# Both attentions: the computing engines' loops over head groups and batches, written out

## The edit

On PE, ACT, DVE and POOL the loops of `groups` become Python loops: all 32 bodies of each attention stand in the instruction stream one after another, with constant wait counts and constant addresses. The increments that `settle` put behind waits go from these four engines in the attentions (13 places), and waits that in a loop stood for every step are left out only for the first one. SyncE's loops, which issue the transposes and loads, stay as they are. The instructions that compute are the same and in the same order.

```diff
@@ split_hi (ScalarE, weight halves of the next group)
             act.wait_ge(s_prep, PREP * (group + 1))
-            if not isinstance(group, int):
+            if group > 0:
                 act.wait_ge(s_y, 2 * B * (group - 1) + 2)
-            settle(act, s_passed)
...
@@ act_k, act_qk, act_v: the same two edits each
-            if not isinstance(a, int):
+            if a > 1:
                 act.wait_ge(s_kflip[tt], 16 * a - 16)
-            settle(act, s_passed)
...
@@ pool_norm
-            elif not isinstance(i, int):
+            elif i > 1:
                 pool.wait_ge(s_flip[h + 2], 16 * i - 16)
-            settle(pool, s_passed)
...
@@ groups
-            with eng.Fori(0, NG - 1) as hg:
-                with eng.Fori(0, LOOK) as b:
-                    body(hg * B + b + 1, b, hg % 2, b + 1, hg % 2, extra_look and (lambda n: extra_look(hg + 1, b, n)))
-                with eng.Fori(LOOK, SPLIT) as b:
-                    body(hg * B + b + 1, b, hg % 2, b + 1, hg % 2, None, None, hg + 1 if prepares else None)
-                with eng.Fori(SPLIT, SPLIT_END) as b:
-                    body(hg * B + b + 1, b, hg % 2, b + 1, hg % 2, extra_split and (lambda n: extra_split(hg + 1, b, n)))
-                if SPLIT_END < B - 1:
-                    with eng.Fori(SPLIT_END, B - 1) as b:
-                        body(hg * B + b + 1, b, hg % 2, b + 1, hg % 2, None)
+            for hg in range(NG - 1):
+                for b in range(B - 1):
+                    if b < LOOK:
+                        extra = extra_look and (lambda n: extra_look(hg + 1, b, n))
+                    elif SPLIT <= b < SPLIT_END:
+                        extra = extra_split and (lambda n: extra_split(hg + 1, b, n))
+                    else:
+                        extra = None
+                    body(hg * B + b + 1, b, hg % 2, b + 1, hg % 2, extra, None,
+                         hg + 1 if prepares and b == LOOK else None)
                 body(hg * B + B, B - 1, hg % 2, 0, (hg + 1) % 2, None, hg)
-            with eng.Fori(0, B - 1) as b:
+            for b in range(B - 1):
                 body((NG - 1) * B + b + 1, b, (NG - 1) % 2, b + 1, (NG - 1) % 2, None)
             body(NI, B - 1, (NG - 1) % 2, None, None, None)
```

More of the change, by code:

```diff
@@ L381, in attention @@
             any_valid = s.sb("any_valid", [P, B])
-        s_passed, s_passed_pool, s_passed_dve, s_now = (s.sem(n) for n in ("passed", "passed_pool", "passed_dve", "now"))
+        s_now = s.sem("now")
         s_passed_sp = s.sem("passed_sp")
@@ L903, in dve_bias @@
                 dve.wait_ge(s_exp, 4 * i + h - 1)
-                settle(dve, s_passed_dve)
                 for qt in range(ST):
@@ L1087, in pool_now @@
             pool.wait_ge(s_norm, 4 * i)
-            settle(pool, s_passed_pool)
             nc.gpsimd.tensor_copy(mask_now[:, :].unsqueeze(1), mask_add[:, ds(b, 1), :])
```

## The program it belongs to

```python
x = x + _L0_xattn_ref(_layernorm(x), ctx, Wq, Wk, Wv, Wo, gq, gk)
x = x + _L0_ffn_ref(_layernorm(x), ...)
x = x + _L1_xattn_ref(_layernorm(x), ctx, mask, Wq, Wk, Wv, Wo)
x = x + _L1_ffn_ref(_layernorm(x), ...)
# an attention (the first one also takes rmsnorm of q and k):
scores = jnp.einsum('bqhd,bkhd->bhqk', q, k) * scale
attn = jax.nn.softmax(scores, axis=-1)
out = jnp.einsum('bhqk,bkhd->bqhd', attn, v).reshape(B, Sq, H * D) @ Wo
```

## Baseline

| | us |
|---|---|
| median of 3 runs (lowest, highest) | 2258.14 (2256.45, 2260.02) |
| the profiled execution's own time | 2259.4 |
| its span in the trace | 2258.1 |
| PE busy (89%) | 2010.5 |
| DVE busy (68%) | 1539.5 |
| ACT busy (50%) | 1133.9 |
| POOL busy (34%) | 764.2 |
| DMA queue of instructions q8, q14 | 0.80 and 0.48 MB |
| DMA queue q1 (all data) | 151.73 MB, 29.6% of 16 engines |

### Its profile

How to read it: one execution, slowest core, us unless ns; L and a number is a source line. 1 busy time by engine, 2 the same in 40 slices (tenths; PEclk the granted TensorE clock), 3 DMA queues, 4 the chain that set the end, 5 groups by cost and what they waited for, 6 DMA issues and landing times. The chain is left out here.

```text
span 2258.1 us, 46055 instructions
## 1 busy us (share of the span) xinstructions
PE 2010.5 (89%) x11878; PEld 1160.2 (51%) x11878; DVE 1539.5 (68%) x3514; ACT 1133.9 (50%) x2345; POOL 764.2 (34%) x1398
## 2 busy tenths in 40 slices
PE   2799999999999943999589999999999898999999
PEld 1455555555555521444356666666666553444444
DVE  7687788778877767999768777677666886221221
ACT  4566555655655546777544444435444578211211
POOL 1465555645555532655223333323333010000000
PEclk9899999999999976999689999999999999999999
DMA  4434433433344362000033432432423441000000
GB/s 172 98 75 85 103 74 65 107 84 75 70 85 112 65 205 89 0 0 0 10 85 62 103 53 57 106 52 56 85 57 60 110 123 54 1 19 19 0 19 19
DMA packets 367979, 153.01 MB, mean 68 GB/s; under 512 B 341824, under 2 KB 343872, under 8 KB 366336
## 3 DMA queue, kind: packets, MB, share of 16 engines
q1 hardware_dynamic: 367728, 151.73, 29.6%
q10 hardware_dynamic: 144, 0.00, 0.0%
HBM read 63.58 MB, written 4.21 MB: 30 GB/s over the span
## 5 line engine op out<-in xcount | busy, mean ns | idle before, releaser
L761 ACT ACTIVATE l0x_probs<-l0x_score,l0x_bias,l0x_gain_q 128x256 f32<-128x256 f32 x256 | 142.2, 565 | 215.5 <-DVE l0x_bias L898 214.9
L761 ACT ACTIVATE l1x_probs<-l1x_masked,l1x_bias 128x256 f32<-128x256 f32 x256 | 127.9, 500 | 159.6 <-DVE l1x_halves L933 88.6
L75 PE MATMUL l1x_proj<-l_xT,l1x_W 128*128 (+1 forms) x1536 | 182.3, 275 | 3.9 <-DVEq L1198 2.8
L75 PE MATMUL l0x_proj<-l0x_W,all_cT 128*128 (+1 forms) x768 | 178.4, 382 | 2.8 <-DVEq L1198 2.8
L75 PE MATMUL l0x_out<-l0x_W,l0x_oT 128*128 (+1 forms) x768 | 177.5, 381 | 0.0
L1100 POOL TENSOR_SCALAR l1x_recip_up<-l1x_recip,l1x_mask_now 128x2 f32<-128x2 f32 x128 | 45.9, 358 | 387.7 <-DVE l1x_recip L914 295.6
L75 PE MATMUL l1x_out<-l1x_W,l1x_oT 128*128 (+1 forms) x768 | 172.0, 381 | 0.0
L75 PEld LDWEIGHTS l1x_proj<-l_xT,l1x_W 128*128 (+1 forms) x1536 | 151.3, 99 | 38.4 <-issue 6.0
L75 PE MATMUL l0x_proj<-l0x_W,l_xT 128*128 (+1 forms) x768 | 171.0, 379 | 0.0
L933 DVE SCALAR_TENSOR_TENSOR l0x_halves<-l0x_probs,l0x_recip_up,l0x_halves 128x256 f16<-128x256 f32 x256 | 112.9, 482 | 52.0 <-POOL l0x_halves L1105 49.4
L933 DVE SCALAR_TENSOR_TENSOR l1x_halves<-l1x_probs,l1x_recip_up,l1x_halves 128x256 f16<-128x256 f32 x256 | 115.8, 493 | 35.6 <-POOL l1x_halves L1105 35.5
(11 more groups left out here) (249 smaller groups left out, 4419.0 us busy)
## 6 DMA issues: line engine op xcount, KB each, us to landing
mid_stage<-in_gu_idxT SPq DMA_DIRECT2D x32, 344.0 KB, 4.8
mid_stage<-in_wq SPq DMA_DIRECT2D x8, 1024.0 KB, 5.5
mid_stage<-in_wo SPq DMA_DIRECT2D x8, 1024.0 KB, 8.5
mid_stage<-in_down_idxT SPq DMA_DIRECT2D x42, 128.0 KB, 2.6
all_x<-in_x SPq DMA_DIRECT2D x4, 1024.0 KB, 14.8
f0w_late<-in_out_wT SPq DMA_DIRECT2D x4, 1024.0 KB, 11.1
out_x<-all_x SPq DMA_DIRECT2D x16, 256.0 KB, 2.0
mid_stage<-in_gate_wT SPq DMA_DIRECT2D x3, 1024.0 KB, 5.1
```

The lines of the kernel that those rows point to most:

```text
L75: mm = pe.matmul(out, lhs(a, k), rhs(b, k), start=first and n == 0, stop=last and n == len(passes) - 1)
L761: ins = nc.scalar.activation(probs[:, h % 2, qt, :], src, ACT.Exp, bias=bias[:, h, qt:qt + 1], scale=gain_q[:, qt, h:h + 1] if rms else -1 ...
```

## Expected

The prediction took TensorE to bound both attentions; outer jumps (4 to 11 us) and dropped increments (2 to 3 us) summed to 6 to 14 us, taken as 8: 2258 - 8 = 2250 us, 8 times in 10 between 2235 and 2268.

## Timing with the edit

Faster: a run takes 1.5% less time than it did.

| | before | after |
|---|---|---|
| median, us (lowest, highest) | 2259.08 (2256.45, 2261.08) | 2225.56 (2224.5, 2227.33) |
| ratio after/before, 95% interval | | 0.9851 (0.9839 to 0.9863) |
| first attention, first to last matmul, us | 765.5 | 747.9 |
| second attention, first to last matmul, us | 630.1 | 615.9 |

The kernel is 33.5 us faster. 17.6 us of that lie in the first attention and 14.2 us in the second, by the starts of their matmuls in the two traces; all other stages together give under 2 us.

A forecast was written before the change was run, and what follows sets the result against it.

The forecast's parts named there:

- TensorE bounds both attentions, and only its waits can go: Both attentions: from 140 to 780 us TensorE waits 27.4 us for transposed keys, 9.0 us for transposed probabilities; only 36 us could go.
- TensorE's own jumps and register operations are worth nothing: On TensorE: no gap seen at the turn of an inner loop, so the 28 ordinary turns give almost nothing.
- Four jumps of the outer loop, 4 to 11 us: Two outer jumps per attention, where VectorE stood still 2.71 us at one: each priced at 1 to 2.7 us of TensorE's time.
- Part of a stall is taken up by slack, so 8 us of a sum of 6 to 14: Whole kernel: slack absorbs part of a stall, so 8 us is taken from the 6 to 14 us sum.
- Dropped increments shorten the chain to the keys by 0.05 to 0.1 us in 31 steps, 2 to 3 us in all: Chain through GpSimd, ScalarE, VectorE and two DMA transposes behind the 1.10 us key wait: dropped increments may save 2 to 3 us.
- Ordinary turns and register operations give almost nothing: Inner loops: no gap seen on TensorE or VectorE at a turn, so the 28 ordinary turns give almost nothing.
- The way to the other side: Longer code fetched by DMA stalls a critical engine in each of 64 steps: 35 us lost, 2285 us; slower by over 0.2%: 0.18.

## Afterwards

### Why the prediction was wrong: the direction held, the gain was four times the forecast

The forecast was 2250 us, 8 us faster, with a range from 2235 to 2268; the kernel took 2225.6 us, 33.5 us faster. The gain has two causes. Semaphore increments that GpSimd executed behind its waits had made its serial chain late: putting them back alone cost 14.8 us. VectorE's loops had made VectorE late, mostly at the turns of the outer loop: putting them back alone cost 21.3 us. The prediction had both, at 2 to 3 us and at 4 to 11 us. The two overlap, as their sum of 36.1 us is more than the whole gain. Point by point:

- *TensorE bounds both attentions, and only its waits can go.* This held in the first attention: all of its 17.6 us are in the waits for transposed keys (35.9 to 26.1 us) and transposed probabilities (19.7 to 11.3 us). In the second, 9.6 of 14.2 us are busy time, 602.9 to 593.3 us for the same matmuls; some of it is time at the lower clock behind a turn. The idle time read from the windows, 5 to 6 us in each earlier stretch, was 5.1 and 6.1 us in two of them and 2.5 in the third (1320 to 1460 us).
- *TensorE's own jumps and register operations are worth nothing.* This held: with TensorE alone written out the kernel took 2258.1 us against 2256.5 before; with all engines but TensorE written out it took 2225.7 us, all of the gain.
- *Four jumps of the outer loop, 4 to 11 us.* The mechanism was right, the term a little small: with the outer loop alone written out the kernel took 2244.5 us, 12.0 us less. In the trace before, VectorE alone stood still at the four turns, for 2.0, 2.3, 2.0 and 3.4 us in which its sequencer (the part that reads its instructions) executed nothing. The sequencers of ScalarE and GpSimd went on about 0.2 us behind the same jump, TensorE's 0.06 us. The other engines' loops have no part in it: with loops left on VectorE alone the four stalls (2.1, 1.9, 2.9 and 2.4 us) were there again. TensorE loses more than the stalls, 11.3 us in the four steps with a turn against 9.7 us of stalls. One reason shows at the last turn: TensorE waited 2.82 us, its clock went down to 1.2 GHz, and twelve matmuls behind the wait took 3.6 us instead of 2.3.
- *Part of a stall is taken up by slack, so 8 us of a sum of 6 to 14.* Nothing in the runs shows such a discount: the outer loop alone gave 12.0 us, more than the whole forecast.
- *Dropped increments shorten the chain to the keys by 0.05 to 0.1 us in 31 steps, 2 to 3 us in all.* This step failed, and it is the main cause of the miss: the term is short by 12 us, more than any other. With the increments put back, on GpSimd alone, in a kernel without any loop on the computing engines, the time went from 2225.6 to 2240.4 us: 14.8 us. I took GpSimd's operations for back to back, but each `recip_up` (GpSimd's scaling of the softmax's reciprocal) was followed by a hole of 0.20 us ahead of `halves`, the scaled probabilities (25.7 us idle in the page before, in 128 places of the first attention alone), and its own start hung on an increment as well: VectorE's reciprocal ended at 322.25 us and `recip_up` began at 322.47; after, it began 0.08 us behind the reciprocal. From one `recip_up` to the scaled keys that makes 0.22 us per step; the wait for keys shrank by 9.8 us / 31 = 0.3 us per step. And I counted the first attention only, though the increments also stood in the second, where putting GpSimd's back cost 2.8 us from first to last matmul.
- *Ordinary turns and register operations give almost nothing.* This step failed too, on VectorE. Its loops alone cost 21.3 us, where the outer turns account for about 12, so some 9 us are its inner turns and register operations. Which of the two it is wasn't separated. I had looked for gaps between VectorE's instructions at an inner turn and found none in the first attention. The gaps are elsewhere in the steps: in the trace before, 36 holes of 0.2 to 0.4 us (8.7 us) with nothing to wait for stand ahead of VectorE's weight splits and additions to x, with loops on VectorE alone 28 (7.3 us), and in the kernel after none. They don't prove the cost: with only the outer loop written out they fell to 1.9 us, and outside its turns that kernel was faster by 0.7 us only, less than the uncertainty.
- *The way to the other side: fetching the longer code stalls the engines.* This didn't happen. The recorded instruction queues moved 1.98 MB instead of 1.28, beside 151.73 MB of data, and of VectorE's and ScalarE's idle time in the attentions the trace after leaves no hole over 0.15 us without a wait that explains it (one of 6.6 us on GpSimd is a wait for a semaphore in its sequencer). Writing the code out took stalls away.

Step by step the parts are these: 12.0 us for the outer loop (2256.5 to 2244.5), 4.3 us for the other loops and registers while the increments stay (2244.5 to 2240.2), 14.6 us for the increments (2240.2 to 2225.6). That is 30.9 us and not 33.5, as the kernel before took 2256.5 us beside these runs and 2259.1 beside the kernel after. The 4.3 us are less than the 9 us found on VectorE in a kernel without increments: what one cause is worth depends on whether the other is there, and each difference is uncertain by 2 us or so.

Why a turn costs: the jump back of the outer loop is followed by traffic on a queue of instructions. The DMA view of before, from 461 to 466 us, around the 2.71 us hole:

```profile
q1 hardware_dynamic: 1056, 0.26, 27.3%
q14 instruction: 2, 0.02, 1.1%
```

The three traces with VectorE's loop (the kernel before, TensorE alone written out, loops on VectorE alone) have twelve such jumps, and each shows the same order: an 8 KB packet on q14 0.9 to 1.5 us behind the jump, the next instruction of VectorE's sequencer 2.7 to 4.5 us behind it, and a second packet 0.6 to 1.0 us after that. The kernel after has no packet on q14 between 430 and 465 us, around its turn at 449.6 us. In the Trainium skill, page "Runtime: NRT & Kernel Launch", section "Instruction fetch mechanics", a taken branch whose target isn't in the current two pages forces a DMA fetch before execution goes on, and TensorE's instruction memory is given as four times that of the others. By that rule, the trace agrees: the holes are on VectorE, at the jump back over a whole group's code and not at the short inner jumps, and TensorE has none there. That q14 carries VectorE's code is inferred from these times; q14 moves other packets too. Why ScalarE and GpSimd don't stall stays open in part: a group's code is shorter there, about 285 and 250 instructions (first and second attention) on ScalarE and 210 and 180 on GpSimd against 320 and 390 on VectorE, counted in the trace, but no run varied the length.

Why the increment costs: in the traces with it, GpSimd's sequencer executes an instruction of its own that holds the wait and the increment, and the computing instruction follows without a wait; in the kernel after, the computing instruction itself holds the wait. With the increment 0.20 us lie between `recip_up` and `halves`, without it about 0.1. The page "Advanced Engine Details and Errata" of the Trainium skill, section "Sequencer Loop", says that an engine instruction is pushed into a queue and waits for its semaphores there, while a control instruction is executed by the sequencer itself, and that other engine instructions can be read and queued meanwhile. That the computing instruction is queued late because of the increment is my reading; the traces show the 0.1 us and not where it goes. Taking the increments away while the loops stay wasn't tried, so this study doesn't say whether the loops could have been kept on GpSimd.

### What to carry to other kernels

Before writing out loops on every engine, find the engines whose results the bottleneck waits for: here the loops cost nothing on TensorE, which bounds the kernel, and 21 us on VectorE. Follow the serial chain from one semaphore to the next and count small holes of 0.1 to 0.2 us per link, times links and steps; an instruction that does nothing but stand behind a wait is such a link. Where a loop is wanted, look at its turns for holes with no wait open: here VectorE's sequencer went on at most 0.3 us behind a short inner jump and 2.7 to 4.5 us behind an outer one.

### What the runs showed of the hardware that was not expected

- A semaphore increment placed behind a wait on GpSimd delayed the operation behind it by about 0.1 us (0.20 us idle against 0.09, 0.22 us from release to start against 0.08), also when the wait count was a constant; the eight such places in GpSimd's code made 14.8 us of 2240.
- 4,500 instructions more on TensorE, most of them register operations between its matmuls in the attentions, were free: 2225.7 us with them, 2225.6 us without.
- The jump back of an outer loop stalled VectorE for 1.9 to 3.7 us four times in each of the three kernels that kept it there; where the other three engines had the same loop, their sequencers went on within about 0.2 us.
